# Row gathers on two lanes of landing semaphores, at most two in flight

**Profiler page.** The page is one execution under the profiler, slowest core; times in us unless marked ns, Lnnn a source line. Parts: engine busy times, 40 slices in busy tenths (PEclk is TensorE's granted clock), DMA queues, the critical chain, the costliest instruction groups (busy, mean ns, idle before and its releaser), DMA issues.

```text
span 2237.4 us, 26491 instructions
## 1 busy us (share of the span) xinstructions
PE 1359.0 (61%) x7174; PEld 1085.6 (49%) x7174; DVE 1202.5 (54%) x2265; ACT 643.5 (29%) x2349; POOL 1479.3 (66%) x1199
## 2 busy tenths in 40 slices
PE   2737895001345766565556676667677777677787
PEld 1313442000334655455545565556666666567675
DVE  5333002323655766565656666666566766667662
ACT  3212332010212233233222233333333433334431
POOL 1604204177678888887878888887888888788820
PEclk9877998555668888788887878888888989889998
DMA  5462333473233333333333333333333333333310
GB/s 151 153 163 63 124 130 138 130 206 94 71 96 86 83 84 86 91 88 92 86 93 85 85 85 86 85 85 88 87 86 86 82 86 86 89 89 85 85 32 3
DMA packets 113020, 213.04 MB, mean 95 GB/s; under 512 B 58254, under 2 KB 70133, under 8 KB 108838
## 3 DMA queue, kind: packets, MB, share of 16 engines
q0 software_dynamic: 57264, 152.04, 25.7%
q1 hardware_dynamic: 38688, 25.68, 4.4%
q10 hardware_dynamic: 16892, 33.82, 4.1%
HBM read 170.97 MB, written 44.87 MB: 96 GB/s over the span
## 4 chain that ended last, share of the span: by engine, by line
POOL 56%; issue 17%; PE 4%; POOLq 3%; DVE 1%; ACT 1%; DMA 0%; DVEq 0%; ACTq 0%; SPq 0%
POOL rows L873 52%; PE y_ps L1436 2%; PE hid_ps L1422 1%; POOL node_row L890 1%; POOL out_dram L881 1%; POOL xrows L873 1%; POOLq L886 1%; POOLq L921 1%; POOLq L792 0%; ACT hT L1332 0%; DMA rows<-table,idx_st 0%; POOLq L909 0%; ACT rows L1342 0%; PE agg_ps L1452 0%; POOLq L781 0%
## 5 line engine op out<-in xcount | busy, mean ns | idle before, releaser
L873 POOL DMA_INDIRECT rows<-table,idx_st x1008 | 1287.1, 1277 | 307.1 <-issue 306.8
L1436 PE MATMUL y_ps<-w,hT 128*128 128x256 f32 (+1 forms) x1920 | 514.3, 424 | 476.5 <-ACT hT L1332 458.3
L1436 PEld LDWEIGHTS y_ps<-w,hT 128*128 128x128 f32 (+1 forms) x1920 | 391.5, 211 | 567.8 <-ACT hT L1332 474.5
L1422 PE MATMUL hid_ps<-zT,w 128*128 128x128 f32 (+1 forms) x3840 | 470.4, 281 | 0.0
L1422 PEld LDWEIGHTS hid_ps<-zT,w 128*128 128x128 f32 x3840 | 456.8, 196 | 16.8 <-ACT hT L1332 10.3
L1332 ACT ACTIVATE hT<-hid_ps,b1t 128x128 f32<-128x128 f32 (+1 forms) x960 | 268.7, 370 | 240.1 <-PE hid_ps L1422 237.7
L586 PE MATMUL feat_ps<-wc,xnT 128*125 128x512 f32 x480 | 230.1, 625 | 45.9 <-ACT xnT L519 33.8
L1020 DVE TENSOR_TENSOR rows<-rows,ex 128x2080 f32<-128x2080 f32 (+1 forms) x136 | 256.2, 1903 | 1.7 <-DVE rows L1020 0.2
L1025 DVE TENSOR_TENSOR rows<-rows 128x2080 f32<-128x2080 f32 x106 | 246.2, 2322 | 16.3 <-ACT rows L1342 11.0
L983 DVE TENSOR_TENSOR score<-score,rows 128x160 f32<-128x160 f32 x30 | 9.8, 325 | 451.1 <-SPq L838 386.8
L1311 ACT ACTIVATE th<-e_diff 128x160 f32<-128x160 f32 x30 | 10.1, 336 | 746.0 <-DVE e_diff L1001 746.0
(11 more groups left out here) (172 smaller groups left out, 943.1 us busy)
## 6 DMA issues: line engine op xcount, KB each, us to landing
table<-stage ACTq DMA_DIRECT2D x30, 1031.2 KB
rows<-table,idx_st POOLq DMA_INDIRECT x1008, 2.8
w<-in_L_ffn_W_dram SPq DMA_DIRECT2D x16, 512.0 KB, 14.3
blocks<-edge_row SPq DMA_DIRECT2D x1, 4351.5 KB, 30.3
x_all<-in_x_dram SPq DMA_DIRECT2D x3, 1250.0 KB
node_tab<-x_all SPq DMA_DIRECT2D x3, 1250.0 KB
wc<-_L_gnn_conv_weights_dram ACTq DMA_DIRECT2D x16, 128.0 KB, 6.7
attnb<-in_L_gnn_attn_l_dram SPq DMA_DIRECT2D x1, 1024.0 KB, 11.0
```

Source lines behind the costliest of these rows:

```text
L873: q.indirect_dma_start(buf[:, k, :], None, table, bass.IndirectOffsetOnAxis(idx[:, col + k:col + k + 1], 0)).then_inc(landed, 16)
L1422: last = t.matmul(hid_ps[e % 2][:, m * P:m * P + n], w1[:, e, k, m * P:(m + 1) * P], zT[:, k, 0:n], start=(k == 0), stop=(k == KD - 1))
L1436: last = t.matmul(y_ps[p % 2][0:n, (e % 2) * D:(e % 2 + 1) * D], hT[e % 2][:, k, 0:n], w2[:, e, k, :], start=(k == 0), stop=(k == KH - 1))
```

**Timings so far.**

| | before |
|---|---|
| median of 3 runs | 2236.18 us (2224.03 to 2236.27) |
| the profiled execution, its time | 2239.1 us |
| its span | 2237.4 us |
| GpSimd (POOL) busy | 1479.3 us, 66% |
| TensorE (PE) busy | 1359.0 us, 61% |
| VectorE (DVE) busy | 1202.5 us, 54% |
| ScalarE (ACT) busy | 643.5 us, 29% |
| indirect DMA queue, share of the 16 DMA engines | 25.7% |
| mean granted TensorE clock | 0.824 of full |

**Reference program.**

```python
x = x + gnn(layernorm(x), conv_weights, attn_l, attn_r, h_bias, src, dst, edge_type_8)
x = x + ffn(layernorm(x)[None], gate_w, gate_b, W1, b1, W2, b2)[0]

def gnn(...):
    feat_all = jnp.einsum('ni,rhid->rnhd', inputs, conv_weights)
    feat_src_e = feat_all[edge_type, edge_src]
    feat_dst_e = feat_all[edge_type, edge_dst]
    el = jnp.sum(feat_src_e * attn_l[edge_type], axis=-1)
    er = jnp.sum(feat_dst_e * attn_r[edge_type], axis=-1)
    e = jax.nn.leaky_relu(el + er, negative_slope=0.2)
    m = jax.ops.segment_max(e, edge_dst, num_segments=N_NODES)
    ex = jnp.exp(e - m[edge_dst])
    alpha = ex / jax.ops.segment_sum(ex, edge_dst, num_segments=N_NODES)[edge_dst]
    h = jax.ops.segment_sum(alpha[..., None] * feat_src_e, edge_dst, num_segments=N_NODES)
    return h.reshape(N_NODES, OUT_FEAT) + h_bias

def ffn(...):
    # top 2 of 8 experts, each gelu(x @ W1 + b1) @ W2 + b2, mixed by the gate
```

**Change tried.** Each group of slots gets two landing semaphores, one for its even and one for its odd slots, and the gathers are issued in pairs, one on each. Ahead of a gather GpSimd waits until the gather before it on the same lane has landed, also across groups of one window; only the first pair of a window has no such wait. A register `issued` for each buffer counts the pairs of the group whose number depends on the degree. SyncE and VectorE wait for both lanes. The gathers, their order, and the `xrows` gathers of high degrees stay the same.

```diff
--- before.py
+++ after.py
@@ -724,7 +724,7 @@
     const_ok = sem("const_ok")
     idx_staged = sem("idx_staged")
     xidx_staged = sem("xidx_staged")
-    row_landed = [[sem(f"row_landed{i}_{k}") for k in range(PAIRED)] for i in range(2)]
+    row_landed = [[[sem(f"row_landed{i}_{k}_{lane}") for lane in range(2)] for k in range(PAIRED)] for i in range(2)]
     xrow_landed = sem("xrow_landed")
     last_ready = sem("last_ready")
     xrows_ready = sem("xrows_ready")
@@ -830,11 +830,13 @@
 
         def relay(use, landed, degree, limits, slots, ready):
 
-            sp.reg_add(use, use, 16 * HALF)
+            sp.reg_add(use, use, 16 * HALF // len(landed))
             for limit in limits:
                 with sp.If(degree > limit):
-                    sp.reg_add(use, use, 16 * slots)
-            sp.wait_ge(landed, sp.snap(use, min_val=16 * HALF))
+                    sp.reg_add(use, use, 16 * slots // len(landed))
+            due = sp.snap(use, min_val=8 * HALF)
+            for lane in landed:
+                sp.wait_ge(lane, due)
             sp.sem_inc(ready, 1)
 
         def degree_of(w):
@@ -851,7 +853,7 @@
             degree = degree_of(w)
 
             def batch(s, i, c):
-                relay(xuses, xrow_landed, degree, [i * SLOTS + HALF], HALF, xrows_ready)
+                relay(xuses, [xrow_landed], degree, [i * SLOTS + HALF], HALF, xrows_ready)
 
             further_batches(sp, nb, batch, lambda c: None)
             bt.leave(w, nb, g)
@@ -867,6 +869,9 @@
         bt = Batches(pool, "pool")
         chunks = pool.alloc_register("pool_chunks")
         pool.reg_mov(chunks, 0)
+        issued = [pool.alloc_register(f"issued{i}") for i in range(2)]
+        for reg in issued:
+            pool.reg_mov(reg, 0)
 
         def gather(buf, landed, idx, slots, col=0):
             for k in slots:
@@ -891,26 +896,42 @@
                                  bass.IndirectOffsetOnAxis(idx_st[par][:, NS:NS + 1], 0)
                                  ).then_inc(node_landed[par], 16)
 
-            for n, s in enumerate((1, 3, 2, 0)):
+            tail = 0 if isinstance(w, int) else pool.snap(issued[par], min_val=16)
+
+            def two(s, k, wait):
+
+                for lane in range(2):
+                    if wait is not None:
+                        pool.wait_ge(row_landed[par][wait[0]][lane],
+                                     (tail if wait[0] == PAIRED - 1 else half * (8 * SLOTS)) + 16 * wait[1])
+                        alone(pool, pool_passed)
+                    gather(rows[par], row_landed[par][s][lane], idx_st[par], [s * SLOTS + k + lane])
+
+            wait = None
+            for turn, s in enumerate((1, 3, 2, 0)):
                 if not isinstance(w, int) or w >= 2:
                     if s:
-                        pool.wait_ge(folded, (w - 2) * 3 + (n + 1))
+                        pool.wait_ge(folded, (w - 2) * 3 + (turn + 1))
                     else:
                         pool.wait_ge(agg_ok, w - 1)
                     alone(pool, pool_passed)
-                lo = s * SLOTS
-                gather(rows[par], row_landed[par][s], idx_st[par], range(lo, lo + (HALF if s == 3 else SLOTS)))
+                n = HALF if s == PAIRED - 1 else SLOTS
+                for k in range(0, n, 2):
+                    two(s, k, wait)
+                    wait = s, k // 2 + 1
             if isinstance(w, int):
                 pool.wait_ge(cleared, 1)
-
-            def more(lo):
-
-                if lo < NS:
-                    with pool.If(degree > lo):
-                        gather(rows[par], row_landed[par][PAIRED - 1], idx_st[par], range(lo, lo + STEP))
-                        more(lo + STEP)
-
-            more(NS - 3 * HALF)
+            pool.reg_add(issued[par], issued[par], 8 * HALF)
+
+            def more(k, wait):
+
+                if k < 2 * SLOTS:
+                    with pool.If(degree > (PAIRED - 1) * SLOTS + k):
+                        pool.reg_add(issued[par], issued[par], 16)
+                        two(PAIRED - 1, k, wait)
+                        more(k + 2, (PAIRED - 1, k // 2 + 1))
+
+            more(HALF, wait)
 
         def window(w, par, half):
 
@@ -992,7 +1013,8 @@
 
             def landed():
                 for s in range(PAIRED - 1):
-                    dve.wait_ge(row_landed[par][s], (half + 1) * (16 * SLOTS))
+                    for lane in range(2):
+                        dve.wait_ge(row_landed[par][s][lane], (half + 1) * (8 * SLOTS))
                 dve.wait_ge(last_ready, w + 1)
 
             scores(st, par, NS, slice(0, NS), rows[par][:, :, AGG:ROW], landed, ebuf[:])
```

**Effect.** Change in run time: +22.1%.

| | before | after |
|---|---|---|
| median of 10 runs each | 2232.86 us | 2726.78 us (2715.97 to 2736.06) |
| ratio to before | 1 | 1.2212, 95% interval 1.2187 to 1.2237 |
| span of the profiled execution | 2237.4 us | 2717.6 us |
| GpSimd (POOL) busy | 1479.3 us, 66% | 1394.9 us, 51% |
| first to last row gather starts at | 437.7 to 2141.4 us | 427.1 to 2622.9 us |

The kernel became 22% slower. The page of the kernel after: the last chain, then the two groups of indirect DMAs that changed (busy and mean, then idle time before them and what ended most of it).

A forecast was written before the change was run, and what follows sets the result against it. The prediction took GpSimd's issue of row gathers to bound the kernel from about 437 us on. It added 418 us for fast pairs and 20 us for mixed pairs: 2236 + 438 = 2674 us, given as 2670 us, range 2510 to 2780.

The forecast's parts named there:

- GpSimd's issue of row gathers bounds the kernel, with no slack: From about 437 us on, GpSimd's issue of 1008 row gathers sets the end, so all added time lengthens the kernel.
- A pair takes a landing of 2.8 us and a restart of 0.8 to 1.0 us, about 3.7 us: On GpSimd, a pair of row gathers goes from 2.5 us to about 3.7 us, losing 1.2 us.
- Holds cost 418 + 20 us: Waits before row gathers: 348 fast pairs lose 1.2 us each, 418 us, plus 20 us for mixed pairs.
- The time of the long gathers stays: Some 265 row gathers beside VectorE's wide operations keep about 1.25 us extra each; their pairs already take 5 us.
- Nothing is added outside the pairs of row gathers: The sum held only losses in row-gather pairs, 418 and 20 us, with no term for the rest of GpSimd's work.
- The way to the other side: Queueing makes row gathers long; two in flight remove 330 us each, waits add about 220 us: 2125 us; chance faster 0.04.

**Why the prediction was right, and where it was off.**

The main cause of the 22%: **GpSimd has to wait in place until an earlier row gather has landed.** A landing takes 2.8 us after the issue, and the gather that waited for it starts about 0.8 us after that: the median distance of a row gather from the second before it is 3.61 us where neither of those two was a long one. The change allows only two gathers into that time, and issuing two takes just 2.5 us. The idle time ahead of the row gathers rose by 482 us. With the same kind of waits looking four gathers back the kernel took 2314.4 us and that idle time was 317 us instead of 789; with one gather in flight it took 4440.35 us; with the two lanes and no waits 2225.11 us. A second, smaller cost, 92 us, lies before the `node_row` gather that opens each window. The forecast of 2670 us (2510 to 2780) rested on the first cost alone, and its range held the 2726.78 us. Point by point:

- *GpSimd's issue of row gathers bounds the kernel, with no slack.* Right. The stretch of row gathers grew by 492 us and the span by 480 us (this stretch began 10.6 us earlier). The other engines' work there did not change (VectorE 1034 us before, 1033 us after); the time between was idle.
- *A pair takes a landing of 2.8 us and a restart of 0.8 to 1.0 us, about 3.7 us.* Nearly right. The landing was 2.8 us, the pair 3.6 us, which leaves 0.8 us for the restart.
- *Holds cost 418 + 20 us, because long gathers hide their waits.* Slightly too small: 482 us. Summed over the timeline after, 423 us of it lie before gathers whose two predecessors both took under 1.1 us: 740 gathers, or 370 pairs at 1.14 us, where 348 pairs at 1.2 us were assumed. There were more such pairs, as only 192 gathers were long and not 265, and each cost less. Before gathers with a long one among the two lie 57 us; here the forecast put 20 us, and this is the part that was mis-sized.
- *The time of the long gathers stays.* Missed, a gain of 84.5 us. Gathers over 1.1 us were 247 before and 192 after, and their excess over 0.946 us fell from 332 to 248 us. With one in flight only 101 gathers were long, with an excess of 144 us. Nearly all of them overlap a VectorE operation on two tensors of over 1.5 us: 239 of the 247 before, 189 of the 192 after, 97 of the 101 with one in flight; of the 761 short gathers before only 73 do. So a likely reason for the gain is that fewer gathers meet these operations when they are issued more slowly. That the meeting makes them long is read from where they stand; no run took the wide operations away.
- *Nothing is added outside the pairs of row gathers.* This is the step that failed: the `node_row` gather that opens each window lost 92 us. The forecast put this at nothing without a reason. While gathers are queued ahead, GpSimd's queue passes the loads, branches and waits between windows under them; after a close wait it reaches them only when the last gather is being issued, and they stand bare, 2.3 to 2.6 and 5.2 to 5.6 us in alternate windows from the sixth on. The queue's records show it: in the kernel before its branch at the end of the loop lies 13 us ahead of the `node_row` gather behind it, in the kernel after it comes 3 us after the start of the last row gather, with no gather left to cover what follows. And two further kernels show it: 648 waits looking at groups far back cost nothing (2231.94 us), 168 waits looking four back at the end of windows cost 47 us (2279.83 us). That the total came out within 2.1% is luck in part: these 92 us and the 84.5 us gained on long gathers were both left out, and they nearly cancelled.
- *The way to the other side: the long gathers are long because many are queued.* It did not happen. With one gather in flight 101 gathers were still long, and 99 of them started with no other row gather in flight. In the kernel after, with at most two, seven gathers in a row beside VectorE's wide operations took 2.09 to 2.66 us each. Two of them:

```profile
1289.92 2.66 POOL L878 DMA_INDIRECT rows<-table,idx_st  x1 [0.30 <-issue]
1292.89 2.10 POOL L878 DMA_INDIRECT rows<-table,idx_st  x1 [0.30 <-issue]
```

VectorE ran these at the same time:

```profile
1289.44 2.33 DVE L1042 TENSOR_TENSOR rows<-rows,ex 128x2080 f32<-128x2080 f32 x1
1291.84 4.72 DVE L1047 TENSOR_TENSOR rows<-rows 128x2080 f32<-128x2080 f32 x2
```

Two places of the Trainium skill bear on this. The Trainium skill's page "DMA: Bandwidth & Descriptors", section Anatomy of one DMA — SWDGE (gpsimd) path, gives a fit for DMAs issued by GpSimd of about 2.0 us plus the bytes over 436 GB/s, and says that most of the fixed part is the receipt of the write. For a gather of 128 x 1,056 bytes an estimate by that page is 2.3 us; the traces show 2.8 us from the start of the issue, of which 0.95 us is GpSimd's own work, and the measured number is the one to count with. That it is fixed the traces bear out, 2.8 us as a median with one, two, three and four allowed in flight and with no limit. The Trainium skill's page "Advanced Engine Details and Errata", section Sequencer and Instruction Queues, says that engine instructions can be queued while a control instruction executes, and gives GpSimd's queue a depth of 8. The traces agree with the first: in the kernel before the queue's work between windows runs while gathers execute (0.30 us idle), and it stands bare when a wait allows only two to four gathers ahead. The depth itself no run here measured.

**What to carry to other kernels.**

A cap on DMAs in flight, enforced by the engine that issues them, costs nothing only if the capped number takes longer to issue than one needs to land plus the restart: here 3.6 us against 1.25 us for each gather, so three or more (held for 33 us in all with three in flight, for 10 us with four). Even then the waits should look far enough back that the engine's queue can run ahead over branches and loads; look at the idle time before the first instruction after a loop boundary, not only at the instructions that wait. Extra waits that are met long before they are reached were free.

**What the runs showed that was not expected.**

- 648 waits, each with a semaphore increment, on GpSimd's queue cost no measurable time (ratio 0.9993, 0.9978 to 1.0008) where each looked at a whole group at least five gathers back.
- The work between two windows on GpSimd's queue, invisible in the profile before (0.30 us idle), left 5.2 to 5.6 us bare in every other window and about 2.4 us in the ones between, after waits that looked two gathers back. Looking four back left mostly 4.1 and 2.2 us. A loop iteration holds two windows, and the difference lies at its end: in the 13 jumps back of the loop 2.9 to 3.3 us pass between the queue's branch and its next record, and in the kernel before 3.0 to 3.6 us, under gathers already handed out. What fills this time no run shows.
- The granted TensorE clock fell with the pace of the gathers: 0.824 before, 0.766 after, 0.661 with one in flight. TensorE has 4% of the last chain before and 3% after, and its busy time hardly moved (1359.0 to 1361.3 us).
